# One register load per step, addresses computed behind each large matmul, small matmuls between large ones

## The edit

The five numbers of each of a step's four tiles are stored side by side, so that one load brings the twenty numbers of a step into registers; it stands ahead of the matmuls of the step's last tile. The addresses of the next tile's blocks are computed one large and one small block at a time, after each large matmul. The small matmuls no longer follow the five large ones but stand between them, one after each of the first four. The tile's semaphore is raised by the last large matmul.

```diff
-INFO = 8
+SPOTS = 24
...
-                        def find_blocks(n):
-
-                            k, q = divmod(n, QUADS)
-                            spots = [pe.alloc_register(f"spot{n}_{j}") for j in range(1 + SUBS)]
-                            pe.load(spots, tile_info[0:1, q * STEPS1 + k, 0:1 + SUBS])
...
-                            for block in blocks:
-                                pe.lower_ap(block, for_matmul_weights=True)
-                            return blocks
...
+                        def load_spots(k):
+
+                            found = [pe.alloc_register(f"spot{k}_{j}") for j in range(QUADS * (1 + SUBS))]
+                            pe.load(found, spots[0:1, k, 0:QUADS * (1 + SUBS)])
...
+                        def find(blocks, b):
+                            for of in blocks:
+                                for block in of[b:b + 1]:
+                                    pe.lower_ap(block, for_matmul_weights=True)
+
+                        def gather(k, q, blocks, ahead):
                             n = k * QUADS + q
                             if n >= 3:
                                 pe.wait_ge(tile_moved, n - 2)
                             for b in range(DST_BLOCKS):
                                 if not q:
                                     pe.wait_ge(hot_ready, k * DST_BLOCKS + b + 1)
-                                nc.tensor.matmul(acc[n % 3][:, 0:TILE], blocks[b],
-                                                 hot[k % 2][b][:, q * TILE:(q + 1) * TILE], start=(b == 0), stop=(b == DST_BLOCKS - 1))
-                            ahead = find_blocks(n + 1) if n + 1 < TILES else None
-                            if not q:
-                                pe.wait_ge(source_in[k % 3], 16 * (k // 3 + 1))
-                            for j in range(SUBS):
-                                at = q * TILE + j * P
-                                last = nc.tensor.matmul(acc[n % 3][:, TILE + j * P:TILE + (j + 1) * P],
-                                                        blocks[DST_BLOCKS + j],
-                                                        source[k % 3][:, at:at + P], start=True, stop=True)
+                                last = nc.tensor.matmul(acc[n % 3][:, 0:TILE], blocks[0][b], hot[k % 2][b][:, q * TILE:(q + 1) * TILE],
+                                                        start=(b == 0), stop=(b == DST_BLOCKS - 1))
+                                if ahead:
+                                    find(ahead, b)
+                                if b < SUBS:
+                                    if not q and not b:
+                                        pe.wait_ge(source_in[k % 3], 16 * (k // 3 + 1))
+                                    at = q * TILE + b * P
+                                    nc.tensor.matmul(acc[n % 3][:, TILE + b * P:TILE + (b + 1) * P], blocks[1][b], source[k % 3][:, at:at + P],
+                                                     start=True, stop=True)
                             last.then_inc(tile_done, 1)
-                            return ahead
...
                         for k in range(STEPS1):
                             for q in range(QUADS):
-                                blocks = gather(k, q, blocks)
+                                if q == QUADS - 1 and k < LAST1:
+                                    found = load_spots(k + 1)
+                                ahead = blocks_of(found, (q + 1) % QUADS) if q < QUADS - 1 or k < LAST1 else None
+                                gather(k, q, blocks, ahead)
+                                blocks = ahead
```

More of the change, by code:

```diff
@@ L170, in program @@
         bucket_steps = sb("bucket_steps", [1, BUCKETS], I32)
-        tile_info = sb("tile_info", [1, TILES, INFO], I16)
+        spots = sb("spots", [1, STEPS1, SPOTS], I16)
         group_base = sb("group_base", [P, PER])
@@ L758, in slots_by_group @@
                         link(V.scalar_tensor_tensor(sub_key[:, :], sub_group[:, :], -float(HI), sub_key[:, :], ALU.mult, ALU.add))
-                        of_tile = lambda of, j: of[:, :].rearrange("o (t j) -> o t j", j=SUBS)[:, :, j]
-                        link(V.memset(tile_info[:, :, :], 0))
-                        link(V.tensor_scalar(tile_info[:, :, 0], of_tile(sub_group, 0), float(DST_BLOCKS * P), None, ALU.mult))
+                        link(V.memset(spots[:, :, :], 0))
+                        spot_of = spots[:, :, 0:QUADS * (1 + SUBS)].rearrange("o k (q f) -> o q k f", q=QUADS)
+                        by_step = lambda of: of[:, :].rearrange("o (q k j) -> o q k j", q=QUADS, j=SUBS)
+                        link(V.tensor_scalar(spot_of[:, :, :, 0], by_step(sub_group)[:, :, :, 0], float(DST_BLOCKS * P), None, ALU.mult))
                         for j in range(SUBS):
-                            link(V.tensor_scalar(tile_info[:, :, 1 + j], of_tile(sub_key, j), float(P), None, ALU.mult))
+                            link(V.tensor_scalar(spot_of[:, :, :, 1 + j], by_step(sub_key)[:, :, :, j], float(P), None, ALU.mult))
                         key_of(cross_key[:, :], cross_key[:, :])
@@ L1378, in _, with blocks_of @@
                         table = parts[:, :, :, :].rearrange("p b s c -> p (b s c)")
-                        def find_blocks(n):
-                            k, q = divmod(n, QUADS)
-                            spots = [pe.alloc_register(f"spot{n}_{j}") for j in range(1 + SUBS)]
-                            pe.load(spots, tile_info[0:1, q * STEPS1 + k, 0:1 + SUBS])
-                            at = [pe.snap(r, donate=True, min_val=0, max_val=(HI - (1 if j else DST_BLOCKS)) * P) for j, r in enumerate(spots)]
-                            blocks = ([table[:, b * P:][:, bass.ds(at[0], P)] for b in range(DST_BLOCKS)]
-                                      + [table[:, bass.ds(a, P)] for a in at[1:]])
-                            for block in blocks:
-                                pe.lower_ap(block, for_matmul_weights=True)
-                            return blocks
-                        def gather(k, q, blocks):
+                        def load_spots(k):
+                            found = [pe.alloc_register(f"spot{k}_{j}") for j in range(QUADS * (1 + SUBS))]
+                            pe.load(found, spots[0:1, k, 0:QUADS * (1 + SUBS)])
+                            return [pe.snap(r, donate=True, min_val=0, max_val=(HI - (1 if j % (1 + SUBS) else DST_BLOCKS)) * P)
+                                    for j, r in enumerate(found)]
+                        def blocks_of(found, q):
+                            first, *sources = found[q * (1 + SUBS):(q + 1) * (1 + SUBS)]
+                            return ([table[:, b * P:][:, bass.ds(first, P)] for b in range(DST_BLOCKS)],
+                                    [table[:, bass.ds(a, P)] for a in sources])
+                        def find(blocks, b):
[3 more added lines that the diff above has]
+                        def gather(k, q, blocks, ahead):
                             n = k * QUADS + q
@@ L1421, in sum_up @@
                             last.then_inc(sum_done, 1)
-                        blocks = find_blocks(0)
+                        found = load_spots(0)
+                        blocks = blocks_of(found, 0)
+                        for b in range(DST_BLOCKS):
+                            find(blocks, b)
                         for k in range(STEPS1):
                             for q in range(QUADS):
-                                blocks = gather(k, q, blocks)
+                                if q == QUADS - 1 and k < LAST1:
[3 more added lines that the diff above has]
+                                blocks = ahead
                                 if q == 1 and k:
```

## The computation

```python
def step(f, _):
    up = jnp.maximum(f[edge_dst] - f[edge_src], 0.0) * sqrt_w
    inf_norm = jax.ops.segment_max(up, edge_src, num_segments=n)
    inf_norm = jnp.maximum(inf_norm, 0.0)
    return (f + inf_norm, None)
out, _ = jax.lax.scan(step, signal, None, length=itr)   # itr = 10
```

## The kernel as it stood

| what | value |
|---|---|
| time, median of 3 runs | 12237.67 us |
| profiled execution: its own time, its span | 12239.14 us, 12237.4 us |
| mean granted TensorE clock | 0.895 |
| PE matmul busy | 7368.1 us (60%) |
| PE weight load busy | 3581.6 us (29%) |
| DVE busy | 7227.6 us (59%) |
| ACT busy | 4546.2 us (37%) |
| POOL busy | 6025.5 us (49%) |

### Its profile

One profiled execution on the slowest core, in us unless ns is written; L12 is line 12 of the kernel. 1 busy time (PEld: TensorE's weight loads), 2 busy tenths in 40 slices (PEclk: granted clock), 3 DMA queues, 4 the chain that ended last, 5 costly groups with the idle time before them and its releaser, 6 DMA issues. The chain is left out here.

```text
span 12237.4 us, 136059 instructions
## 1 busy us (share of the span) xinstructions
PE 7368.1 (60%) x42704; PEld 3581.6 (29%) x43174; DVE 7227.6 (59%) x9827; ACT 4546.2 (37%) x4359; POOL 6025.5 (49%) x5357
## 2 busy tenths in 40 slices
PE   0302066666076767676676767667687676764665
PEld 0202033333032323232232323223244343432332
DVE  7878055454266666666666666666666565653443
ACT  0000044443044444444344444444454454542333
POOL 0878777777221212222221212222377777776775
PEclk9999998888599999999999999999888787886777
DMA  0100011011665656555565656556411111111111
GB/s 17 54 11 2 1 26 29 24 26 24 205 199 166 198 166 198 166 186 176 165 199 167 196 165 198 167 165 199 129 49 47 44 49 38 49 45 24 26 29 26
DMA packets 910663, 1238.93 MB, mean 101 GB/s; under 512 B 185106, under 2 KB 647122, under 8 KB 909882
## 3 DMA queue, kind: packets, MB, share of 16 engines
q1 hardware_dynamic: 739034, 1167.97, 28.6%
q0 software_dynamic: 170848, 61.17, 4.6%
HBM read 955.93 MB, written 272.71 MB: 100 GB/s over the span
## 5 line engine op out<-in xcount | busy, mean ns | idle before, releaser
L1442 ACT ACTIVATE parts_out<-acc 96x1024 bf16<-96x1024 f32 x2320 | 2366.9, 1020 | 3221.9 <-PE acc L1406 3221.9
L1372 POOL DMA_INDIRECT group_best<-best_dram,best_row x1250 | 1246.6, 997 | 4369.4 <-SPq L1339 4038.5
L1399 PE MATMUL acc<-dst_hot,parts 128*128 128x512 bf16 x11130 | 2816.4, 382 | 858.5 <-DVE dst_hot L1456 694.0
L909 POOL DMA_INDIRECT gathered<-table_dram,gather_index x2219 | 2566.7, 1157 | 785.6 <-issue 711.8
L1456 DVE TENSOR_SCALAR dst_hot<-dst_rows,node_f 128x2048 bf16<-128x2048 int16 x2900 | 2043.3, 739 | 173.9 <-DMA dst_rows<-slot_dst_dram 173.1
L933 DVE TENSOR_SCALAR hot_space<-index_rows,node_f 128x2048 bf16<-128x2048 int16 (+1 forms) x2420 | 1654.4, 739 | 175.1 <-PE acc L1008 75.9
L1008 PE MATMUL bank<-hot_space,parts 128*96 128x512 bf16 x5676 | 1410.0, 407 | 507.0 <-DVE hot_space L933 507.0
L1399 PEld LDWEIGHTS acc<-dst_hot,parts 128*128 x11600 | 1003.4, 98 | 1971.9 <-DVE dst_hot L1456 673.8
L1406 PE MATMUL acc<-source,parts 128*128 128x128 bf16 x9280 | 919.9, 222 | 954.5 <-issue 949.2
L1464 DVE SCALAR_TENSOR_TENSOR risen<-rise,factor 128x512 f32<-128x512 f32 x580 | 401.1, 691 | 1576.1 <-PE rise L1419 1570.1
L283 POOL DMA_INDIRECT got_src<-edges_dram,gather_index x928 | 1092.8, 1178 | 282.8 <-issue 282.5
(11 more groups left out here) (357 smaller groups left out, 5822.8 us busy)
## 6 DMA issues: line engine op xcount, KB each, us to landing
dst_rows<-slot_dst_dram SPq DMA_DIRECT2D x580, 512.0 KB, 4.6
source<-source_dram SPq DMA_DIRECT2D x580, 512.0 KB
factor<-slot_weight_dram SPq DMA_DIRECT2D x580, 256.0 KB
best_dram<-best_out SPq DMA_DIRECT2D x580, 256.0 KB
scan_dram<-staged SPq DMA_DIRECT2D x110, 592.0 KB, 3.2
index_rows<-hot_index_dram SPq DMA_DIRECT2D x111, 512.0 KB, 3.8
joined<-slot_inside_dram SPq DMA_DIRECT2D x580, 64.0 KB
gathered<-table_dram,gather_index POOLq DMA_INDIRECT x2219, 2.3
```

The costliest lines, as they stand in the source:

```text
L909: pool.indirect_dma_start(gathered[k % 2][:, t, :], None, table_dram, bass.IndirectOffsetOnAxis(ap=gather_index[o][:, at:at + 1], axis=0)) ...
L1372: pool.indirect_dma_start(group_best[:, g, h, :], None, best_dram, bass.IndirectOffsetOnAxis(ap=best_row[:, i:i + 1], axis=0)).then_inc(en ...
L1399: nc.tensor.matmul(acc[n % 3][:, 0:TILE], blocks[b], hot[k % 2][b][:, q * TILE:(q + 1) * TILE], start=(b == 0), stop=(b == DST_BLOCKS - 1))
L1442: act.activation(moved[n % (2 * QUADS)][:, :], acc[n % 3][0:SPLIT, :], ACT.Copy).then_inc(tile_moved, 1)
```

## On the chip

Change in run time: +12.0%.

With the change the kernel takes 13710.35 us (median of 8 runs, 13655.6 to 13750.69) against 12236.76 us (8 runs, 12233.23 to 12253.01): 1.1204 times as long, with a 95% interval of 1.1184 to 1.1224. That is 1474 us more, or 2.5 us for each of the 580 steps.

What follows compares the result with a forecast made beforehand. TensorE's instruction stream was taken as the bound; saving two thirds of its 1.64 us gap, 1.1 us per step or 640 us, gave 11600 us, with 8 chances in 10 between 11200 and 12150.

Steps and rivals of the forecast that it cites:

- What bounds the loop: Main loop: TensorE's instruction stream bounds the 8.73 us step; VectorE sits idle 2.97 us per step until TensorE has the differences.
- The idle time is the loads and the addresses: Ahead of the small matmuls, TensorE's 1.64 us "issue" idle per step is where register load and nine address computations stand.
- The change removes three of four loads: Ahead of the small matmuls: fewer loads, addresses only spread out; two thirds of the gap expected to go, 640 us.
- the case in which twenty numbers cost four times five: Register load: if loading twenty numbers costs four times loading five, nothing is saved but the better spreading.
- The way to the other side that was named: Between large matmuls: address stalls add 0.1 us per tile over 2320 tiles, 12470 us; slower by over 0.2%: chance 0.11.
- VectorE's own floor: Loop step: VectorE's own work lets a step fall from 8.73 to 5.8 us, so it does not stop the gain soon.

## Afterwards

### Why the prediction was wrong

The forecast was 11600 us, and the kernel took 13710 us. The main cause: one load of twenty registers does not save three loads. It keeps the sequencer 4.74 us, about as long as the four loads of 1.23 us that it replaces. Queued matmuls covered a part of each of the four; they cover 1.7 us of the single one, which leaves a pause of 3.07 us per step, behind which the clock is low. With the small matmuls still woven between the large ones, but the twenty numbers loaded in two or in four portions, the kernel took 12794 us both times, 586 and 550 us more than the kernel before beside it instead of 1474; with the single load but the old order of matmuls it took 13190 us, still 946 us more than before.

- **What bounds the loop: right.** The forecast said that TensorE's instruction stream does, because VectorE waits for it in each step. It does before and after.
- **The idle time is the loads and the addresses: right.** In the kernel before, a load of 1.23 us and 0.5 us of address computations stood behind each five large matmuls, and what these did not cover was the pause. The old order with its loads replaced by register moves, so that every step gathers the blocks of the first, took 11318 us, 890 us less than the kernel before beside it. All nine addresses then still stood between large and small matmuls, and there was no pause: the loads are the part that matters. Without loads, weave and spread addresses brought nothing either: 11355 us against 11318 in the old order, one run each.
- **"The change removes three of four loads": the step that failed.** The forecast counted instructions and took two thirds of the idle time ahead of the small matmuls as saved, 640 us. But reading costs by the number: the trace has 1.23 us for five numbers, 2.53 for ten and 4.74 for twenty. Woven, the step was 7.0 us without loads and 9.5 us with twenty numbers per step, no matter whether they came in four loads or in two. The prediction did name the case in which twenty numbers cost four times five, and said that nothing would be saved then. That is the case that came, but the prediction gave it no loss: the idle time for "issue" did not fall by two thirds of 1.64 us per step but rose to 3.3 us.
- **What covers a load: missing.** Before, each load stood right behind five large matmuls, which ran for 1.25 us while the sequencer read; with the addresses, 0.4 to 0.8 us of it showed. One run of queued matmuls cannot cover 4.7 us. With four loads of five in the woven stream, ahead of each tile, the clock stayed full and the kernel still took 550 us more than before, over a third of the loss. The largest of its pauses, 1.62 us, is a load right behind the drain at a step's end, where TensorE waits until all its matmuls are done; before, five large matmuls stood between that drain and the load. So the place is the likely price, but it is not shown apart: a weave with the loads behind the large matmuls, or the old order with the loads ahead of the tiles, was not tried.
- **The clock: missing.** With what the longer pause itself adds it is the larger part, 1474 - 550 = 924 us between one load and four. Over 100 us inside an iteration the granted clock was 0.80 in the changed kernel, 1.00 before and with four loads, 0.97 with two. After the pause a large and a small matmul took 0.53 us together instead of 0.27. Over all ten iterations TensorE was busy 7.6 us per step for the same matmuls, and 6.3 us with four loads; that is 1.3 us of the 1.6 us between these two kernels, the rest being longer pauses. The clock could not be set apart from the pause that brings it on, so this split is read from busy times, not from a run of its own; a pause of this length without a load was not tried.
- **The way to the other side that was named** was small stalls between large matmuls from the addresses. It did not happen: the matmuls inside a tile run without a pause.

Two statements of the Trainium skill bear on this. Its page "Runtime: NRT & Kernel Launch", section "Instruction fetch mechanics", says of loads at the launch of a kernel that a load into sequencer registers takes about 200 ns per register even in bulk. By it twenty would take an estimated 4 us. The trace here shows 4.74 us for twenty numbers from SBUF and 1.23 us for five, 0.24 us per number: that it goes by the number agrees, and the price is somewhat higher. Its page "TensorE: Matmul & The Clock Gate", Part 1 ("The HAM clock gate"), says that the array runs at 1.2 GHz after idleness and at 2.4 GHz after sustained work. The trace agrees: the granted clock is 0.59 in the 4.2 us behind the pause, 0.98 in the next 6.8 us.

### What to carry to other kernels

Price a register load by the numbers it brings, here 0.24 us each, and not by the instruction; joining loads does not make them cheaper. Look for the load in the trace by its line, for the page leaves register instructions out. Put each load right behind the longest run of queued matmuls, in portions that this run can cover, and not right behind a drain. And where TensorE must pause, several short pauses are better than a long one of nearly the same sum: here 3.07 us at once came with a fifth less clock, and the same reading in two or four parts with nearly none of that.

### What the runs showed of the hardware that was not expected

- A register load on TensorE's sequencer holds back the matmuls behind it, also those that do not use its numbers. In the changed kernel the last tile's matmuls had their addresses before the load began, and still the first started at 7012.11 us, when the load of 4.73 us from 7007.3 us was over. Matmuls already queued went on: 1.7 us of them here, 3.1 us with the load behind the large matmuls.
- The matmuls right behind a long pause may still be fast: in the step shown the first two large ones after the 3.07 us took 0.38 us, the next 0.61 to 0.63; in the following step the first took 0.59 us at once. In the kernel with two loads of ten a pause of 1.97 us was followed by large matmuls of 0.45 and then 0.63 us, and one of 1.68 us by large ones of 0.38; the clock was 0.97 in the mean there, and the time that of four short pauses.
- Register arithmetic can hide behind matmuls, but not behind a load. The nine addresses of a tile are four register instructions of some 0.07 us in the kernel before, 0.5 us from the first to the last. Between the large and the small matmuls of the old order without loads such instructions left no pause; behind a load, in the kernel before, they stood inside it.
- Without register loads this loop takes 11320 to 11360 us in either order of the matmuls, with steps of 6.9 to 7.0 us. In the woven one TensorE is then busy 87.5% of the time inside an iteration, and VectorE waits for transfers instead of TensorE, so 5.8 us per step, which the prediction took as VectorE's own floor, is not reached.
